# Two score products per head instead of transposed probabilities, in the first of two attention layers

**Profiler page.** One profiled execution on the slowest core, in us unless ns is written; L12 is line 12 of the kernel. 1 busy time (PEld: TensorE's weight loads), 2 busy tenths in 40 slices (PEclk: granted clock), 3 DMA queues, 4 the chain that ended last, 5 costly groups with the idle time before them and its releaser, 6 DMA issues. The chain is left out here.

```text
span 963.9 us, 30049 instructions
## 1 busy us (share of the span) xinstructions
PE 900.5 (93%) x8399; PEld 790.6 (82%) x8399; DVE 675.8 (70%) x2149; ACT 692.5 (72%) x2690; POOL 446.3 (46%) x739
## 2 busy tenths in 40 slices
PE   3899999999999969999997899999999999999996
PEld 1677777777766759999996799999999999999995
DVE  5688888888888873222222788887877777777873
ACT  1898888888878944323323999987788778887882
POOL 4033433434433452111114777766666666666542
PEclk9999999999999979999997999999999999999998
DMA  4776667666666612222231111221122112211110
GB/s 128 226 223 194 197 201 217 207 197 195 220 204 204 199 32 81 71 72 65 71 98 39 34 62 62 67 65 62 41 65 63 61 41 64 65 60 46 51 51 9
DMA packets 113590, 103.87 MB, mean 108 GB/s; under 512 B 11793, under 2 KB 100659, under 8 KB 113526
## 3 DMA queue, kind: packets, MB, share of 16 engines
q1 hardware_dynamic: 106626, 88.81, 29.1%
q0 software_dynamic: 6112, 13.90, 4.7%
q10 hardware_dynamic: 788, 0.39, 0.1%
HBM read 56.53 MB, written 46.53 MB: 107 GB/s over the span
## 5 line engine op out<-in xcount | busy, mean ns | idle before, releaser
L641 ACT ACTIVATE PR<-PR,nmx 128x128 f32<-128x128 f32 x512 | 198.0, 390 | 7.5 <-DVE nmx L840 4.9
L641 ACT ACTIVATE PR<-bank,nmx 128x128 f32<-128x128 f32 x512 | 182.2, 384 | 8.2 <-issue 7.7
L334 POOL TENSOR_TENSOR PR<-PR,rden 128x512 f32<-128x512 f32 x128 | 133.6, 1044 | 94.2 <-DVE rden L845 87.0
L1120 PE MATMUL bank<-ident,PR 128*128 128x128 f32 x1024 | 156.4, 276 | 4.2 <-POOL PR L334 1.7
L1120 PEld LDWEIGHTS bank<-ident,PR 128*128 128x128 f32 x1024 | 118.8, 141 | 48.2 <-issue 39.7
L641 ACT ACTIVATION_READ_ACCUMULATOR PR<-bank,nmx 128x1 f32 x512 | 114.8, 224 | 0.0
L1330 PE MATMUL bank<-XCT,wqk 128*128 128x128 f32 x864 | 110.2, 282 | 0.4 <-ACT XCT L629 0.4
L732 ACT ACTIVATE H<-bank 128x512 f32<-128x512 f32 x70 | 41.8, 597 | 90.4 <-PE bank L1305 90.4
L1330 PEld LDWEIGHTS bank<-XCT,wqk 128*128 128x128 f32 x864 | 103.0, 195 | 3.5 <-ACT XCT L629 0.7
L641 ACT ACTIVATION_READ_ACCUMULATOR PR<-PR,nmx 128x1 f32 x512 | 97.0, 189 | 0.0
L840 DVE TENSOR_REDUCE nmx<-bank 128x4 f32<-128x512 f32 x128 | 86.5, 677 | 14.8 <-PE bank L1138 14.1
(11 more groups left out here) (192 smaller groups left out, 2087.8 us busy)
## 6 DMA issues: line engine op xcount, KB each, us to landing
second_layer_values<-wide SPq DMA_DIRECT2D x32, 512.0 KB, 3.0
wide<-second_layer_values SPq DMA_DIRECT2D x32, 512.0 KB
expert_outputs<-HF SPq DMA_DIRECT2D x32, 256.0 KB
expert_outputs<-HF SPq DMA_DIRECT2D x64, 128.0 KB, 1.9
KBD<-expert_outputs SPq DMA_DIRECT2D x128, 64.0 KB
QS<-expert_outputs SPq DMA_DIRECT2D x32, 256.0 KB
PR<-expert_inputs SPq DMA_DIRECT2D x36, 128.0 KB, 2.0
expert_outputs<-PR POOLq DMA_DIRECT2D x35, 128.0 KB, 2.0
```

The costliest lines, as they stand in the source:

```text
L334: nc.gpsimd.tensor_tensor(unit, unit, rden[:, p, G * g:G * g + G].unsqueeze(2).broadcast_to([P, G, P]), ALU.mult).then_inc(s["nm"], 1)
L641: last = nc.scalar.activation(PR[:, g, j * P:(j + 1) * P], scored, ACT.Exp, bias=nmx[:, p, h:h + 1], accum_out=den[:, p, h:h + 1])
L1120: last = nc.tensor.transpose(T_BANK[g % 2][:, j * P:(j + 1) * P], PR[:, g, j * P:(j + 1) * P], ident[:])
```

**Timings so far.**

- median of 3 runs: 966.47 us (966.41 to 966.96)
- the profiled execution, its time / its span: 965.63 / 963.9 us
- busy over the span: TensorE, VectorE, ScalarE, GpSimd: 900.5, 675.8, 692.5, 446.3 us
- first layer, 200 to 300 us: TensorE, VectorE, ScalarE, GpSimd busy: 94.02, 86.38, 84.33, 40.34 of 100 us
- 330 to 345 us: the same: 13.39, 11.18, 13.89, 6.50 of 15 us
- 345 to 360 us: the same: 8.04, 11.03, 2.78, 8.88 of 15 us
- bytes moved over the span: 103.87 MB, mean 108 GB/s

**Computes.**

```python
def _L0_xattn_ref(q, k, v, attention_mask, Wq, bq, Wk, bk, Wv, bv, Wo, bo):
    qm = _split_heads(q @ Wq.T + bq)
    km = _split_heads(k @ Wk.T + bk)
    vm = _split_heads(v @ Wv.T + bv)
    scores = jnp.einsum('bnlh,bnph->bnlp', qm, km) / np.sqrt(HEAD_DIM).astype(np.float32)
    scores = jnp.where(mask, scores, MASK_FILL)
    attn = jax.nn.softmax(scores, axis=-1)
    out = jnp.einsum('bnlp,bnph->bnlh', attn, vm)
    return out.transpose(0, 2, 1, 3).reshape(B, L, D_MODEL) @ Wo.T + bo
...
x = x + _L0_xattn_ref(_layernorm(x), ctx, ctx, mask_keys, ...)
x = x + _L0_ffn_ref(_layernorm(x), w_gate, w1, w2)       # 8 experts, the best two of each token
x = x + _L1_xattn_ref(_layernorm(x), ctx, mask_queries, ...)   # 16 heads of width 64
x = x + _L1_ffn_ref(_layernorm(x), w1, b1, w2, b2)
```

**Patch.** The scores are computed twice. The first time, in six groups of three heads (the last has one), they serve the row maxima alone. The maxima are turned by TensorE, split in two parts (`TOP`) and moved by a transfer into two extra rows of block-diagonal queries (`QBD`), which ScalarE copies from `QS`. A second product of dense keys (`KS`) with `QBD` then gives the scores already transposed, with the maximum subtracted; ScalarE's exponential writes the transposed probabilities, with the mask as a bias. The row sums come out of the value product through columns of ones in `VZ`; the result is turned, normalised by VectorE, turned back, and copied by VectorE. The mask enters the first scores as one extra row of the operands. Two of the key parts go from VectorE to GpSimd. The value and output biases are folded into one row that GpSimd adds. The pipeline reaches from 4 sequences ahead to 7 behind (before: 3 and 4), every engine has another order of a step, the upper half of the experts' weights is loaded after the first layer, and the second layer's first two loads of values are started during the experts' part. The second layer's steps are otherwise the same.

```diff
-            over_steps(pe, step0, -3, NB + 3, 3, 4)
+AHEAD0, BEHIND0 = 4, 7
+FIRST0, LAST0 = -AHEAD0, NB - 1 + BEHIND0
...
 # SyncE
+            def move_tops(m, p):
+                wait_apart(sp, (a["tl"], m + 1), (a["st"], NG * (m - 1)))
+                for i in range(2):
+                    sp.dma_start(QBD[96 + i:97 + i, p, :, :].bitcast(FP32), TOP[:, i, :].bitcast(FP32)).then_inc(a["tw"], 16)
...
+                if exists(n):
+                    read_queries(n, p)
+                    read_blocks(n, p)
                 if exists(n + 1):
+                    spread_queries(n + 1, q)
+                    spread_keys(n + 1, q)
+                if exists(n):
+                    store_values(n)
+                if exists(n - 1):
+                    move_tops(n - 1, q)
+                if exists(n):
+                    read_keys_dense(n, p)
...
 # ScalarE
+            def query_blocks(m, p, j):
+                rows, count = slice(32 * j, 32 * j + 32), NG if j == 0 else NG - 1
+                nc.scalar.activation(QBD[rows, p, j::HG, :], QS[rows, p, 0:count, :], ACT.Copy).then_inc(a["qb"], 1)
...
+            def exponentials0(m, p, g):
+                wait_apart(act, (a["st"], NG * m + g + 1), *([(a["pv"], m - 1)] if g == 0 else []))
+                count = heads_of(g)
+                nc.scalar.activation(PT[p][:, HG * g:HG * g + count, :],
+                                     ST_BANK[g % 2][:, 0:count * P].rearrange("p (j s) -> p j s", j=count), ACT.Exp,
+                                     bias=fill_k[:, bass.ds(m, 1)]).then_inc(a["e"], 1)
...
-                if exists(n):
-                    exponentials(a, n, p, 3)
-                    read_PT(a, n, 1)
...
 # VectorE
+            def normalise(m, p):
+                for t in range(2):
+                    ...
+                    last = nc.vector.tensor_tensor(ON[:, DH1 * t:DH1 * t + DH1]..., rows, rden..., ALU.mult)
+            def read_turned(m, p):
+                nc.vector.tensor_copy(OT0[:, p, :], ONT_BANK).then_inc(a["oT"], 1)
...
 # TensorE
-                    mm(S_BANK[g % 2][:].rearrange("p (j k) -> p j k", j=G), ones3[:],
-                       mk_rows[:, bass.ds(m * P, P)].unsqueeze(1).broadcast_to([P, G, P]), start=True, stop=False,
-                       skip_group_check=True)
-                    mm(S_BANK[g % 2][:], QS[:, p, g, :], KBD[:, p, g, :, :].rearrange("p j s -> p (j s)"),
-                       start=False, stop=True, skip_group_check=True).then_inc(a["s"], 1)
...
-                    transpose_unit(a, n - 1, 1)
...
+            def scores0(m, p, g):
+                wait(pe, a["mx"], NG * m + g - 1)
+                mm(S_BANK[g % 2][:, 0:count * P], QS[0:97, p, g, :],
+                   KBD[0:97, p, HG * g:HG * g + count, :].rearrange("p j s -> p (j s)"),
+                   start=True, stop=True).then_inc(a["s"], 1)
+            def turn_tops(m, p):
+                pe.wait_ge(a["mx"], NG * (m + 1))
+                nc.tensor.transpose(TOP_BANK, nmx[:, p, :], ident[:]).then_inc(a["top"], 1)
+            def turned_scores(m, p, g):
+                if g == 0:
+                    wait_apart(pe, (a["ks"], 16 * (m + 1)), (a["qb"], HG * (m + 1)), (a["tw"], 32 * (m + 1)))
+                wait(pe, a["e"], NG * m + g - 1)
+                mm(ST_BANK[g % 2][:, 0:count * P], KS[0:98, p, g, :],
+                   QBD[0:98, p, HG * g:HG * g + count, :].rearrange("p j s -> p (j s)"),
+                   start=True, stop=True).then_inc(a["st"], 1)
+            def turn_sums(m):        # two 128x128 transposes
+            def turn_normalised(m):  # one
...
+                    scores0(n - 1, q, 2)
+                    project_out(n - 4, p)
+                    scores0(n - 1, q, 3)
+                    project_keys_queries(n + 1, q)
+                    turned_scores(n - 2, p, 0)
+                    counts(n - 7)
+                    turn_sums(n - 3)
+                    turned_scores(n - 2, p, 1)
+                    scores0(n - 1, q, 4)
+                    scores0(n - 1, q, 5)
+                    turned_scores(n - 2, p, 2)
+                    project_v1(n, p, 1)
+                    turn_normalised(n - 3)
+                    turned_scores(n - 2, p, 3)
+                    logits(n - 6)
+                    turned_scores(n - 2, p, 4)
+                    turn_tops(n - 1, q)
+                    project_v0(n, p)
+                    project_v1(n + 1, q, 0)
+                    turned_scores(n - 2, p, 5)
+                    turn_rows(n - 5)
+                    transpose_in(a, n + 2, p, True)
+                    scores0(n, p, 0)
+                    scores0(n, p, 1)
+                    values0(n - 2, p)
```

More of the change, by code:

```diff
@@ L49 @@
 FILL0 = 1e8
+MASK_ROW = 1e4
 FILL1 = 1e6
[L53 to L62, removed]
+AHEAD0, BEHIND0 = 4, 7
+LOOP0 = 2 * ((BEHIND0 + 2) // 2)
+FIRST0, LAST0 = -AHEAD0, NB - 1 + BEHIND0
 def over_steps(engine, step, first, last, ahead, behind=2, between=None, every=3):
@@ L202, in build @@
         PR = sb("PR", [P, NU, G * P])
-        PTC = w1[:, 0:NU, :]
-        PT0 = [YT[:, g // 2, PAIRS + 4 * (g % 2):PAIRS + 4 * (g % 2) + 4, :].rearrange("p j s -> p (j s)") for g in range(NU)]
+        PTC = w1_low[:, 0:NU, :]
+        PT = (PR[:].rearrange("p u (j s) -> p (u j) s", s=P), YT[:, 1, :, :])
         XND = sb("XND", [P, P])
@@ L428, in load_piece, with read_blocks @@
                     sp.dma_start(f2[:, chunk, :], ffn_w2.rearrange("(c p) d -> p c d", p=P)[:, chunk, :]).then_inc(ld_ffn, 16)
+            def read_blocks(m, p):
+                if isinstance(m, int) and m < 2:
+                    sp.wait_ge(blocks_set, m + 1)
+                    sp.wait_ge(rows_moved, 32)
+                wait_apart(sp, (a["kw"], 16 * (m + 1)), (a["s"], NG * (m - 1)))
+                rows = spread(p, 1).rearrange("(g j x) s -> j x g s", g=NG, j=HG)
+                for j in range(HG):
+                    count = NG if j == 0 else NG - 1
+                    sp.dma_start(KBD[32 * j:32 * j + 32, p, j::HG, :].bitcast(FP32), rows[j][:, 0:count, :]).then_inc(a["bd"], 16)
+                sp.dma_start(KBD[96:97, p, :, :].bitcast(FP32),
+                             mask_dram[bass.ds(m, 1), :].unsqueeze(1).broadcast_to([1, NH, P])).then_inc(a["bd"], 16)
@@ L458, in step0 @@
+                    spread_keys(n + 1, q)
[5 more added lines that the diff above has]
+                    read_keys_dense(n, p)
+                if isinstance(n, int) and n == -1:
+                    mask_rows()
                 if not isinstance(n, int):
                     load_piece(n)
-                if isinstance(n, int) and n == -2:
-                    sp.wait_ge(rows_zeroed, 1)
-                    sp.wait_ge(parts_ready, 1)
-                    for r in range(3):
-                        sp.dma_start(brow[r:r + 1, :, :], brow_b[0:1, :, r, :]).then_inc(rows_moved, 16)
@@ L471, in _ @@
                          ctx_in[KEYS_A:KEYS_AHEAD].rearrange("b s d -> s b d")).then_inc(ld_gate, 16)
-            sp.wait_ge(rows_zeroed, 3)
+            sp.wait_ge(a["st"], NG * NB)
+            for e in range(4, NE):
+                sp.dma_start(w1_high[:, e - 4, :], moe_w1[e]).then_inc(ld_w0, 16)
+                sp.dma_start(w2_high[:, e - 4, :, :], moe_w2[e].rearrange("(c p) d -> p c d", p=P)).then_inc(ld_w0, 16)
             sp.wait_ge(rt["counts"], 1)
@@ L502, in step1 @@
                     load_ctx(sp, c, n + 2, p)
-                if exists(n):
-                    wait(sp, c["pv"], NU * (n - 1))
-                    sp.dma_start(V1[:, p, :, :].rearrange("p h d -> p (h d)"), v_dram[n]).then_inc(c[f"v{p}"], 16)
+                if exists(n) and not (isinstance(n, int) and n < 2):
+                    sp.wait_ge(c["pv"], NU * (n - 1))
+                    load_values(sp, n, p)
                 if exists(n - 3):
@@ L516, in _ @@
             nc.gpsimd.memset(ident[:], 0.0).then_inc(pool_self, 1)
-            nc.gpsimd.memset(patt[0:1, 3:], 0.0)
-            for k in range(3):
-                nc.gpsimd.memset(patt[0:1, k:k + 1], bf16_parts(FILL0)[k])
-            nc.gpsimd.memset(one1[:], 1.0)
             nc.gpsimd.memset(expo[:], -0.5)
@@ new lines, in key_low, with keep_rows, scatter_rows @@
+            def key_low(m):
+                wait_apart(pool, (a["kh"], m + 1))
+                nc.gpsimd.tensor_tensor(PARTS[:, 1, :].bitcast(FP32R), KC, PARTS[:, 0, :], ALU.subtract).then_inc(a["kl"], 1)
+            def keep_rows(m, p):
+                wait_apart(pool, (rt["xn"], m + 1), *([(rt[f"sc{p}"], 2 * loads(m - 2, p))] if exists(m - 2) else []))
+                nc.gpsimd.tensor_copy(XK[:, p, :], XND[:]).then_inc(rt["kept"], 1)
+            def scatter_rows(m, p):
+                for k in range(2):
+                    wait_apart(pool, (rt["placed"], m + 1), (rt["kept"], m + 1))
+                    nc.gpsimd.indirect_dma_start(xs, bass.IndirectOffsetOnAxis(scat_idx[:, p, k:k + 1], 0), XK[:, p, :],
```

(113 more changed lines are left out.)

866 lines of the change are left out of this document (468 added, 398 removed).

**After the run.** Slower: a run takes 2.0% more time than it did.

After the change the kernel takes 985.74 us, the median of 8 runs (983.68 to 990.29); the kernel before took 966.34 us beside it (964.39 to 966.98, 8 runs). The ratio is 1.0205, with a 95% interval of 1.0186 to 1.0224: about 19 us slower. The profiled execution took 987.63 us, its span is 985.9 us.

What follows compares the result with a forecast made beforehand. The prediction took TensorE to set the first layer's pace; steps falling from 10.1 to 8.9 us save about 39 us over 32 steps, less 15 us for the deeper pipeline and setup, giving 942 us, range 918 to 972.

Steps and rivals of the forecast that it cites:

- the engines' sums: First layer, predicted work per step after the change: TensorE about 8.2 us, ScalarE about 8.1, VectorE about 7.7.
- TensorE sets the pace: First layer before the change: TensorE, busy 94.97 of 100 us, was taken to set the step of 10.1 us.
- Chained as they are, I expect steps of 8.9 us: First layer: no engine much above 8 us, step 8.9 us with the chaining, saving about 39 us over 32 steps.
- ScalarE's three terms: First-layer step on ScalarE: 2.9 us for exponentials, 2.4 for query blocks, 2.9 for the rest, given as about 8.1.
- I take off 15 us, an estimate.: Pipeline ends: four steps deeper, one more memory trip in the drain and a larger setup reduce the saving by 15 us.
- The rival, 982 us,: First layer: waits for grown transfers hold the step at 10.1 us, only longer fill and drain remain; chance of slower 0.18.

**Why the prediction was wrong.**

The forecast was 942 us: 39 us saved by 32 steps of 8.9 instead of 10.1 us, less 15 us for a longer start and drain. It came to 985.7, slower than before. Of the 44 us between, about 36 lie in the steps, which were to save 39 us and saved 2.8, and about 9 in start and drain. The step of the prediction that failed is the one from the engines' sums to a step of 8.9 us: the step measured 9.96 us, because it isn't set by the engines that compute. The size of the drain failed beside it.

**The main cause of the slowdown is the drain.** From the last sequence's first row maximum to the experts' first product the kernel before took 35.9 us and the changed one 58.7, 22.8 us more, and the 31 steps between gave back only 2.8 us (10.05 to 9.96 each). The pipeline ends seven sequences behind instead of four, and a drained step does little work but keeps its whole chain of handoffs. After that first row maximum VectorE still adds four sequences to the rows (`X`) in the changed kernel:

```profile
339.01 0.28 DVE L1067 TENSOR_TENSOR X<-bank,X 128x128 f32<-128x128 f32 x1
347.97 0.29 DVE L1067 TENSOR_TENSOR X<-bank,X 128x128 f32<-128x128 f32 x1 [2.80 <-PE bank L1472]
355.67 0.29 DVE L1067 TENSOR_TENSOR X<-bank,X 128x128 f32<-128x128 f32 x1 [2.80 <-PE bank L1472]
...
362.59 0.29 DVE L1067 TENSOR_TENSOR X<-bank,X 128x128 f32<-128x128 f32 x1
```

In the kernel before two were left, at 344.95 and 349.63. That is where 15 of the 22.8 us lie. In the routing behind it GpSimd's track (start, duration) shows steps of 6.4 us in the changed kernel, from copy (L634) to copy:

```profile
360.01 0.29 POOL L634 COPY wide<-XND 128x128 f32<-128x128 f32 x1 [4.27 <-DMA expert_inputs<-wide,scat_idx]
...
362.56 1.10 POOL L640 DMA_INDIRECT expert_inputs<-wide,scat_idx  x1 [0.92 <-DVE scat_idx L1138]
363.97 0.96 POOL L640 DMA_INDIRECT expert_inputs<-wide,scat_idx  x1 [0.30 <-issue]
...
366.38 0.29 POOL L634 COPY wide<-XND 128x128 f32<-128x128 f32 x1 [0.83 <-DMA expert_inputs<-wide,scat_idx]
...
372.71 0.29 POOL L634 COPY wide<-XND 128x128 f32<-128x128 f32 x1 [0.80 <-DMA expert_inputs<-wide,scat_idx]
```

In the kernel before they followed at 4.3 to 4.6 us:

```profile
347.72 0.28 POOL L562 COPY wide<-XND 128x128 f32<-128x128 f32 x1
...
352.01 0.29 POOL L562 COPY wide<-XND 128x128 f32<-128x128 f32 x1 [0.29 <-DMA expert_inputs<-wide,scat_idx]
...
356.58 0.29 POOL L562 COPY wide<-XND 128x128 f32<-128x128 f32 x1 [1.42 <-DMA expert_inputs<-wide,scat_idx]
```

In the changed order one such step is a closed ring: copy of the rows, normalised rows (VectorE), turn (TensorE), copy out of the bank, scatter index, two scatters, their landing, the next copy. An estimate from the traces: from the last sequence's first row maximum to the end of its routing four drained steps took 20.4 us before, 5.1 each, and seven took 44.6 after, 6.4 each; three further steps at the old price are 15.3 us, and 8.9 us are the dearer steps. With the scatters left out of both kernels the growth is still 16.9 us (34.0 to 50.9), so most of it isn't theirs. Six more buffers for the scattered rows took 4 us off the drain in the trace, and no time beyond the noise. No run changed the depth alone, so that the depth causes the growth is read from the traces and not shown by an experiment. Nor was another rival tested: the one copy that waited 4.27 us, where the other waits were 0.7 to 1.5, stands right behind eight loads of the experts' weights (256 KB each, issued from 351.4 to 356.4 us), which the change moved to this place.

**"TensorE sets the pace": the baseline was misread.** The step failed that took 10.1 us as the pace of the engines' work, 95% TensorE. When GpSimd's two scatters a step were left out of the unchanged kernel, its step fell from 10.05 to 9.48 us and the kernel to 942.09 us, with the same TensorE work: the scatters hold back TensorE's completion signals, and with them went 0.57 us of each step. TensorE's waits for the copy that hangs on the value product and for the sum behind that, 10.1 us in 200 or 0.5 us a step, are gone in that run. The change does nothing about the scatters; the changed kernel's step falls by 0.43 when the scatters are left out. From 9.48 us, steps of 8.9 would have saved 18 us and not 39. The trace before showed it: VectorE, which takes the value product out of its bank, idled 7.6 us in 200 ahead of that for a product that was over.

```profile
L943 DVE TENSOR_TENSOR OT<-bank,RTS 128x128 f32<-128x128 f32 x20 | 5.8, 292 | 7.6 <-PE bank L1145 7.6
```

**"Chained as they are, I expect steps of 8.9 us": two limits outside the engine sums.** The sums for TensorE, ScalarE and VectorE (8.2, 8.1, 7.7 us; ScalarE's three terms add up to 8.2) were nearly right: the changed kernel is busy 8.7, 7.3 and 7.1 us of a step of 9.96, and with the scatters out and two transfers issued by ScalarE instead of SyncE the step was 9.05 us, at the end of the loop 8.36. What they left out is, first, SyncE's own list. It went from ten issues a step with 58.9 us of waits in 200, which is slack, to thirteen and more with 8.2. Two further issues with no further bytes lengthened the step by 0.76 us in the trace, and the kernel by 19 us; moving two away shortened the kernel by 7 us. Second, the held signal: in the new order ScalarE's copy of the next values waits until the value product has read the old ones, and TensorE's next projection waits for that copy (14.2 us in 200). Once the list is eased this ends last: two issues moved gave 0.10 us a step with the scatters in, 0.48 without. I counted the engines that compute and left the issuing one out. The Trainium skill's page "Perfetto Trace Analysis" (What "DMA-bound" means) names such a case, a kernel bound by the sequencer that issues its DMAs, with that engine's track solid with DMA slices. This trace agrees in part: SyncE waits 8.2 us in 200, but its issues fill 134.5 us of them (94.6 in the kernel before); the rest lies between issues. Its advice in "DMA Optimizations", to balance DMAs across the engines that can issue them, holds here for ScalarE (7 us faster) and not for a set that also loaded GpSimd (35 us slower).

**The saving, like for like.** With the scatters out of both kernels, and the list eased in the changed one, the steps fall from 9.48 to 9.05 us, 13.1 us over 31. Even that is less than the drain's growth beside it (34.0 to 48.8, 14.8 us): 946.75 us against 942.09 for the unchanged kernel without scatters. In the best case that was run, the change still loses.

**"I take off 15 us, an estimate."** That was the price of a longer start and a deeper drain. The start took 0.8 and the drain 22.8: the size was off by 8.6 us. I had the depth from the diff but didn't time a drained step. Three more at the 5.1 us that one took before would have given 15.3 us, the estimate; what it left out is that a drained step of the new order takes 6.4.

**The rival, 982 us,** held the step at 10.1 with only start and drain left. It came within 4 us, in part by luck: start and drain took 23.6 us where it had 15, and the steps gave 2.8 back. Its reason, waits for the transfers' bytes, is only a part: a further 256 KB a step cost 11 us and raised the DMA share to 0.92, and with the scatters out and two issues moved to ScalarE the step was 9.05 us at a share of 0.91.

What stays open: why the scatters hold back TensorE's signals (only that they do was shown); what depth, order of work and the weights' loads each add to the drain; and what holds the middle steps at 9.13 us with both limits out, where the DMA share is 0.91.

**What to carry to other kernels.**

Before work is taken off the engine that looks busiest, ask whether the step is that work: look for a consumer that starts long after the modelled end of what it waits for, and count the engine that issues the transfers as an engine with its own sum. A deeper pipeline is paid for once at its end; time a drained step in the trace and multiply by the added steps, and ask whether the new order makes each drained step longer, before setting the gain per step against it. And leave a suspected cost out of the old kernel too: a cost that both share explains no difference, however large it is.

**What the runs showed of the hardware.**

GpSimd's indirect scatters, 1.1 and 0.96 us, hold back TensorE's completion signals, until both are over and 0.6 to 0.7 us more (medians), and not those of the other engines: 1.49 and 1.64 us from the last start to the signal in the two kernels, 0.30 without scatters. Leaving them out took 22 us off one kernel and 25 off the other. The Trainium skill's page "Perfetto Trace Analysis" (Tensor Engine Instruction) says that the end of a matmul in the profile is estimated from its size; in the step shown that end was 1.2 us ahead of the copy that hung on it. Without scatters the signal came at that end (0.30 us after the start of a product whose length in the profile is 0.27), so here it is the signal that was late, and not the estimate that was off.

An issue's time on SyncE does not follow its bytes: in the step shown the two transfers of the maxima, 8 KB each, took 1.30 us together, the read of the keys (`KS`), 288 KB, 0.52 us.

In the drain, where TensorE was busy 4.50 of 18 us, the granted clock was 0.50, the lower of its two levels, and a turn of the rows took 0.45 us in the profile instead of 0.30. It stayed there for 27.3 us, where it was 13.7 before: the longer drain also ran slower.
